# Four identity products in front of each of the attention's first 24 query-major score units

**Profiler page.** The page is one execution under the profiler, slowest core; times in us unless marked ns, Lnnn a source line. Parts: engine busy times, 40 slices in busy tenths (PEclk is TensorE's granted clock), DMA queues, the critical chain, the costliest instruction groups (busy, mean ns, idle before and its releaser), DMA issues. The chain is left out here.

```text
span 1789.8 us, 34436 instructions
## 1 busy us (share of the span) xinstructions
PE 1653.4 (92%) x11322; PEld 1005.7 (56%) x11323; DVE 1112.7 (62%) x1603; ACT 864.2 (48%) x1648; POOL 438.0 (24%) x654
## 2 busy tenths in 40 slices
PE   5897999999997899697899789999999999999998
PEld 5564666666664788553799444444444444444435
DVE  5762222222222577686656678888888888887763
ACT  3411222222221333242444068888888888886672
POOL 0002222222221345003640112222222222221220
PEclk9998999999999999799899689999999999998899
DMA  5621111111112222367653253434334334335524
GB/s 178 230 91 30 46 44 45 47 44 44 47 44 59 64 60 70 95 230 261 161 173 127 56 95 82 80 81 80 81 80 80 80 80 80 81 92 96 112 79 147
DMA packets 108628, 167.88 MB, mean 94 GB/s; under 512 B 23012, under 2 KB 72292, under 8 KB 108140
## 3 DMA queue, kind: packets, MB, share of 16 engines
q1 hardware_dynamic: 90588, 132.39, 28.1%
q0 software_dynamic: 10512, 28.72, 6.5%
q10 hardware_dynamic: 7424, 5.35, 0.9%
HBM read 119.45 MB, written 46.42 MB: 93 GB/s over the span
## 5 line engine op out<-in xcount | busy, mean ns | idle before, releaser
L1846 DVE TENSOR_REDUCE top<-ps_attn 128x2 f32<-128x1024 f32 x512 | 602.4, 1220 | 96.6 <-PE ps_attn L1719 58.5
L1830 ACT ACTIVATE prob<-ps_attn 128x512 f32<-128x512 f32 x1024 | 556.2, 595 | 201.7 <-PE ps_attn L1749 145.2
L1742 PE MATMUL ps_attn<-q_stack,k_stack 54*128 54x512 f32 (+3 forms) x1408 | 261.6, 412 | 23.7 <-ACT prob L1830 10.7
L1742 PEld LDWEIGHTS ps_attn<-q_stack,k_stack 54*128 54x128 f32 x1408 | 120.6, 188 | 289.4 <-ACT prob L1830 267.8
L1762 PE MATMUL ps_attn<-prob,v_stage 128*32 128x512 f32 x2048 | 278.6, 617 | 0.0
L1719 PE MATMUL ps_attn<-k_stack,q_stack 52*128 52x512 f32 (+3 forms) x1408 | 218.6, 389 | 18.6 <-DVE top L1846 7.7
L1008 DVE TENSOR_TENSOR hidden<-silu,ps_routed 128x512 f32<-128x512 f32 x71 | 48.8, 688 | 211.7 <-PE ps_routed L929 211.7
L1719 PEld LDWEIGHTS ps_attn<-k_stack,q_stack 52*128 52x128 f32 x1408 | 128.2, 197 | 51.0 <-DVE top L1846 34.3
L1669 POOL TENSOR_SCALAR moe_part<-moe_rows,gate 128x256 f32<-128x256 f32 x64 | 61.3, 963 | 380.4 <-PE ps_attn L1762 363.3
L929 PE MATMUL ps_routed<-wg,rows_t 128*128 x284 | 135.6, 600 | 1.0 <-issue 0.5
L938 PE MATMUL ps_routed<-wd,hidden_t 128*128 x568 | 134.3, 379 | 1.0 <-DVE hidden_t L1013 1.0
(11 more groups left out here) (290 smaller groups left out, 2489.9 us busy)
## 6 DMA issues: line engine op xcount, KB each, us to landing
k_stack<-k_dram SPq DMA_DIRECT2D x192, 128.0 KB
y_rows_dram<-y_rows SPq DMA_DIRECT2D x71, 128.0 KB, 1.7
xn_rows_dram<-xn_stage SPq DMA_DIRECT2D x64, 128.0 KB, 1.7
wi_raw<-in_wi SPq DMA_DIRECT2D x8, 1024.0 KB, 5.3
wo_raw<-in_wo SPq DMA_DIRECT2D x8, 1024.0 KB, 7.8
q_dram<-qk_part SPq DMA_DIRECT2D x16, 512.0 KB, 3.4
k_dram<-qk_part SPq DMA_DIRECT2D x16, 512.0 KB, 3.5
q_stack<-q_dram SPq DMA_DIRECT2D x64, 128.0 KB
```

The source lines that it names most:

```text
L1742: last = T.matmul(ps[:, banks[h], a - half * 512:b - half * 512], ks[s][tile, side, kb * P:(kb + 1) * P].bitcast(F22), qs[s][tile, a:b].bi ...
L1830: nc.scalar.activation(prob[n % PROBS][:, c, :], ps[:, SCORE_BANKS[(4 * n + c) % 3], :], ACT.Exp, scale=UNIT[c % 2]).then_inc(exp_ready, 1)
L1846: V.reduce_max(top[:, half, :, qb], ps[:, 2 * half:2 * half + 2, :], AX.X).then_inc(s1_read, 1)
```

**Starting point.**

| | us |
|---|---|
| median of 3 runs | 1790.65 (1788.04 to 1792.04) |
| the profiled execution's own time | 1791.6 |
| span of its profile | 1789.8 |
| PE busy in the span | 1653.4 (92%) |
| VectorE busy | 1112.7 (62%) |
| ScalarE busy | 864.2 (48%) |
| mean granted TensorE clock | 0.961 |

**Computes.**

```python
x = x + scan_mixer(norm(x)) + routed_experts(norm(x))
xn = norm(x)
q, k, v = heads(xn @ Wqkv + bqkv)                    # 4 batches, 16 heads, 1024 tokens, 16 features
scores = einsum('bqhd,bkhd->bhqk', q, k) / 4 + slope[h] * -abs(i - j)
out = einsum('bhqk,bkhd->bqhd', softmax(scores), v)
x = x + out @ Wout + bout + capacity_experts(xn)
```

**Patch.** Ahead of each of the 24 units that precede the loop, TensorE multiplies a 128 x 128 float32 identity by itself four times into PSUM bank 6. Nothing reads that result; the first real product into bank 6 starts afresh. The four products stand in front of the unit's own wait on VectorE.

```diff
+def keep_busy(nc, bank, const, count):
+
+    for n in range(count):
+        nc.tensor.matmul(bank[:, 0:P], const["ident"], const["ident"], start=True, stop=True)
...
             pe.wait_ge(stack_loaded[0], STACK_LOADS)
             for u in range(UNITS):
+                keep_busy(nc, ps[:, 6, :], const, 4)
                 first(0, 0, u)
             pe.wait_ge(tables_loaded, TABLES)
             pe.wait_ge(stack_loaded[1], STACK_LOADS)
             for u in range(LEAD):
+                keep_busy(nc, ps[:, 6, :], const, 4)
                 first(1, 1, u)
```

**After the run.** Change in run time: +0.71%.

The changed kernel took 1805.03 us (median of 7, 1797.05 to 1807.21) against 1790.09 us (7 runs): a ratio of 1.0071, with a 95% interval of 1.0051 to 1.0090. It is slower by 0.5 to 0.9%. The profile is of an execution of 1797.05 us, the quickest of the seven, with a span of 1795.3 us (1789.8 before) and a mean clock of 0.974 (0.961 before). So the clock is higher and the time longer, and this profile holds only part of the loss.

What follows compares the result with a forecast made beforehand. VectorE was taken to bound the attention's head, reducing the first pair's 16 units in 18.58 us; 3.2 us from low-clock units and 1.2 us from the other 13 made 4.4 us, hence 1795.0 us, range 1791.0 to 1801.0.

Steps and rivals of the forecast that it cites:

- The path to the end: Head of the attention: delay of the first pair's 16th reduction passes through the DMA queue to the end, 4.4 us.
- The faster clock behind it brings little: Between 1020 and 1045 us: TensorE's gain in speed only makes it wait longer for the third pair's loads at 1047.75.
- The other 13 run at about 1.25 us against 1.16: First pair's 16 units: 13 of them run at full clock with a slightly longer period, losing another 1.2 us.
- A similar rise here leaves two to three units: Start of the first pair: two to three low-clock units at about 2.5 us, the third's reduction about 3.2 us late.
- The strongest way to end not slower: First unit's products start inside 4.78 us of idle, keeping full clock: 1.4 us lost, about 1792.0; within 0.2%, chance 0.32.
- the two terms: First pair's 16 units: about 3.2 us from low-clock units and 1.2 us from the other 13.

**Why the prediction was wrong.**

The direction was right, the size was not: 1795.0 us was forecast, with 1801.0 at most, and 1805.03 was measured. The main cause of the loss is that each of the first pair's sixteen score units, with its four products, now takes TensorE longer than VectorE needs to reduce it, at either clock (1.57 us at full clock and 2.82 at the low one, against VectorE's 1.16), and that what stands behind these units starts later by the sum: 8.4 and 13.7 us in the two profiles of the changed kernel. With the products taken away from those sixteen units, and left in front of the eight units behind them, the time was 1793.36 us beside 1791.28, ratio 1.0008 (0.9991 to 1.0026).

**The path to the end: right for this change, but not the only one.** The forecast was that a delay of the sixteenth reduction passes to the end, through the queue that stores the first pair's maxima and then loads the third pair. In two profiles of the changed kernel TensorE did wait for those loads, 2.77 and 3.47 us (2.59 before), and from the transpose of the maxima, which follows the sixteenth reduction, to the end of that wait it took 25.69 and 26.43 us (26.62 before). But TensorE itself also came to that wait 7.3 us later than before, and with two products in front of each unit it didn't wait for the loads at all: there its own units, at the low clock, were last. In seven profiles, of the kernels before, after and of the experiments, the transpose came 20.4 to 34.1 us after the stage began, and from it to the end it always took 763.6 to 768.7 us, so a delay in front of it reaches the end by either path.

**The faster clock behind it brings little: right.** After the change TensorE did the key-major work up to the third pair's loads at full clock and then waited for them all the same. Behind the transpose 2.2 us were made up in the first profile, of the 8.4 lost in front of it.

**"The other 13 run at about 1.25 us against 1.16": too low.** The period at full clock is 1.57 us. Four products were taken as 0.85 us, by scaling a part of 256 columns at 0.21 us down to 128 columns; the eight parts take 1.09 us, 0.136 us each. The unit's own issue, 0.43 us, was about as forecast. Fourteen periods at 0.41 us above VectorE's 1.16 lose 5.8 us, where 1.2 had been put down for thirteen. The Trainium skill, "TensorE: Matmul & The Clock Gate", section "Back-to-back issue gap", says that in a stream of weight loads and products both set the spacing. The trace agrees in so far as 128-column parts, each with a weight load of its own, come 0.136 us apart and not at half of 0.21; no run took the loads away.

**"A similar rise here leaves two to three units" at the low clock: the step that failed.** It took the rise of the clock as something that a busy TensorE gets after a few microseconds. In the execution of 1797.05 us that was so: the clock was up at 1004 us, and the head lost 2.5 us before the full-clock units, where 3.2 had been forecast. In another, of 1801.38 us, it was up only after 1015, and five reductions came 2.82 us apart: 9.5 us were lost up to the sixth reduction and 4.1 in the ten behind it, and the transpose came 34.1 us after the start instead of 20.4. That execution is near the middle of all twelve of the changed kernel, whose median is 1800.9 us. With two products in front of each unit the clock stayed at 0.50 until 1057 us, with TensorE counted busy in 10.00 of every 10 us from 1010 to 1040; those runs took 1802.35 us, about as slow as with four. The Trainium skill, in the same page's section "What's actually happening", says that activity releases the throttle; with two products the trace doesn't bear that out for activity as the profile counts it, as busy time.

**The median.** The five further runs of the same kernel had a median of 1800.42 us, so that a part of the distance to 1805.03 lies in the spread of its executions. No execution near 1805 us was profiled. With about 766 us behind the transpose, its span of 1803.2 would put the transpose some 37 us after the start, as two to three further units at the low clock would; that is an estimate from the two profiles, and it holds only if the stage began at 1000.1 us as in both of them (in other kernels' profiles it began up to 3.6 us later). The mean clock of that execution, 0.970, is no lower than that of the one at 1801.38, so further low-clock units are not shown.

**The strongest way to end not slower: did not happen.** The products began at 1000.05 us, just as the stage opened and not inside the 4.64 us before it. In the execution of 1797.05 us the clock was still 1.00 just before, and it fell all the same within 1000 to 1002 us. With fourteen more products in that gap the first unit did run at full clock, the clock fell during the second all the same, and the time was 1797.94 us, ratio 1.0039 (1.0024 to 1.0053).

What stays open is what decides when the clock rises under such products, and how much of the loss at 1805.03 us each of the two terms has.

**What to carry to other kernels.**

Work that is thrown away still stands in the engine's order: before adding it ahead of a unit, add its time to the unit's own, at the low clock too, and compare with the period of the engine that reads the result. Here 1.09 + 0.43 us stood against 1.16, so the units were late even at full clock. Where another engine sets the pace, as VectorE did in these units before the change, a higher TensorE clock has nothing to gain; and price such products with a row of the same shape, not one scaled from another.

**What the runs showed of the hardware.**

- TensorE counted as busy without a gap doesn't mean that the clock rises. With two identity products and one score unit in turn it stood at 0.50 from 1006 to beyond 1050 us in two kernels, with TensorE busy throughout to 1040 at least; with four in front of each unit it came up in all three profiles, but after 4 us in one and 15 in another.
- The clock can fall while TensorE is busy. With the gap ahead of the stage filled but for 1.51 us it was 1.00 when the units began and fell within about 2 us, during the second unit, in both kernels that were tried so.
- In this kernel a float32 product of 128 x 128 by 128 columns is two parts of 0.136 us at full clock and 0.25 us at the low one (2.00 us for eight), where a part of 256 columns took 0.21 us at full clock.
